# Loading a node table's rows by one register load, and bond rows and indices for two supers at a time

## What was changed

One helper call loads the first rows of a super's four pieces into registers, without run-time bounds checks, in place of four checked loads. Bond rows and near indices are fetched for two supers by one set of transfers (two for the bonds, one for the indices) with semaphores per pair of slots, and the queue waits once per pair, for the products of the later of the two supers that held the slots, in place of a wait on the spreads and one on the products per super. Table rows are still fetched per super.

```diff
         TABLE_SLOTS = 4
-        index_loaded = [sem(name(f"index_loaded{i}")) for i in range(TABLE_SLOTS)]
-        bond_loaded = [sem(name(f"bond_loaded{i}")) for i in range(TABLE_SLOTS)]
+        index_loaded = [sem(name(f"index_loaded{i}")) for i in range(2)]
+        bond_loaded = [sem(name(f"bond_loaded{i}")) for i in range(2)]
...
+        PAIR_SLOTS = TABLE_SLOTS // 2
+        bonds = sb(ctx, name("bonds"), [128, PAIR_SLOTS, 2, GROUP], F32R)
...
-        def load_rows(engine, s, slot, pieces):
-
-            first_rows = [engine.value_load(piece_first[0:1, bass.ds(s * PIECES + w, 1)], min_val=0, max_val=(N - 1) * ROW) for w in pieces]
+        def load_rows(engine, queue, s, slot, pieces):
+
+            _, first_rows = nc.values_load_multi_w_load_instructions(
+                piece_first[0:1, bass.ds(s * PIECES + pieces.start, len(pieces))], engines=[queue], min_val=0, max_val=(N - 1) * ROW,
+                skip_runtime_bounds_check_because="a dst is below N")
             for w, row in zip(pieces, first_rows):
                 engine.dma_start(table_rows[:, slot, w, :, :], edge_table[bass.ds(row, CLOSE_ROWS), :].rearrange("(p c) d -> p c d", c=CLOSE_CHUNKS)
                                  ).then_inc(table_loaded[slot], 16)
 
         def sync_close(sp):
-            def body(s, slot):
+            def edges(s, pair):
+
                 start = s * SUPER if isinstance(s, int) else sp.snap(s * SUPER)
-                second = start + GROUP if isinstance(s, int) else sp.snap(s * SUPER + GROUP)
-                if not early(s, EARLY_SUPERS) and slot == 0:
+                if not early(s, EARLY_SUPERS) and pair == 0:
                     sp.wait_ge(chunk_stored, s * (32 // CHUNK_SUPERS) - 32 * (EARLY_SUPERS // CHUNK_SUPERS - 1))
                     sp.sem_inc(slot_free, 1)
                 if not early(s, TABLE_SLOTS):
-                    sp.wait_ge(spread_done, s * CLOSE_CHUNKS - (TABLE_SLOTS - 1) * CLOSE_CHUNKS)
+                    sp.wait_ge(product_done, s * CLOSE_CHUNKS - (TABLE_SLOTS - 2) * CLOSE_CHUNKS)
                     sp.sem_inc(slot_free, 1)
-                for k, at in enumerate((start, second)):
-                    sp.dma_start(bonds[k * HALF_ROWS:k * HALF_ROWS + SPLIT * BOND, slot, :].bitcast(F32), bond_parts_dram[:, bass.ds(at, GROUP)]
-                                 ).then_inc(bond_loaded[slot], 16)
-                if not early(s, TABLE_SLOTS):
-                    sp.wait_ge(product_done, s * CLOSE_CHUNKS - (TABLE_SLOTS - 1) * CLOSE_CHUNKS)
-                    sp.sem_inc(slot_free, 1)
-                sp.dma_start(near[:, slot, :], row_table[ROWS_DST_NEAR:ROWS_DST_NEAR + 1, bass.ds(start, SUPER)].partition_broadcast(128)).then_inc(index_loaded[slot], 16)
+                parts = bond_parts_dram[:, bass.ds(start, 2 * SUPER)].rearrange("b (s k e) -> b k s e", s=2, k=SUPER_GROUPS)
+                for k in range(SUPER_GROUPS):
+                    sp.dma_start(bonds[k * HALF_ROWS:k * HALF_ROWS + SPLIT * BOND, pair, :, :].bitcast(F32), parts[:, k, :, :]).then_inc(bond_loaded[pair], 16)
+                sp.dma_start(near[:, pair * 2:pair * 2 + 2, :], row_table[ROWS_DST_NEAR:ROWS_DST_NEAR + 1, bass.ds(start, 2 * SUPER)].partition_broadcast(128)
+                             ).then_inc(index_loaded[pair], 16)
+
+            def body(s, slot):
+                if slot % 2 == 0:
+                    edges(s, slot // 2)
                 if not early(s, TABLE_SLOTS):
                     sp.wait_ge(turned_done, s * CLOSE_CHUNKS - (TABLE_SLOTS - 1) * CLOSE_CHUNKS)
                     sp.sem_inc(slot_free, 1)
-                load_rows(sp, s, slot, range(PIECES))
+                load_rows(sp, mybir.EngineType.SP, s, slot, range(PIECES))
 
             fourfold_loop(sp, body, first=EARLY_SUPERS // TABLE_SLOTS)
 
...
-                dve.wait_ge(index_loaded[slot], rounds(s, slot) * 16)
+                dve.wait_ge(index_loaded[slot // 2], rounds(s, slot) * 16)
...
-                    last = nc.tensor.matmul(spread_ps[:, SUPER_GROUPS * c + k, 0:GROUP], spread_close_sb[rows, c, :], bonds[rows, slot, :],
+                    last = nc.tensor.matmul(spread_ps[:, SUPER_GROUPS * c + k, 0:GROUP], spread_close_sb[rows, c, :], bonds[rows, slot // 2, slot % 2, :],
...
-                pe.wait_ge(bond_loaded[slot], rounds(s, slot) * 16 * SUPER_GROUPS)
+                pe.wait_ge(bond_loaded[slot // 2], rounds(s, slot) * 16 * SUPER_GROUPS)
```

## The computation

```python
def _L0_gnn_ref(atom_features, bond_features, pair_indices, kernel, bias):
    edge_mats = (bond_features @ kernel + bias).reshape(e, d, d)      # e = 100000, d = 32, 16 bond features
    neighbors = atom_features[pair_indices[:, 1]]
    transformed = jnp.einsum('eij,ej->ei', edge_mats, neighbors)
    return jax.ops.segment_sum(transformed, pair_indices[:, 0], num_segments=n_atoms)
...
x = _layernorm(x + _L0_gnn_ref(x, edge_attr_16, edge_index_t, ...), axis=-1)
x = _layernorm(x + _L1_gnn_ref(x, edge_attr_16, ..., src, dst), axis=-1)
```

## Where the time went without the edit

| | |
|---|---|
| median of 3 runs | 2198.82 us (2197.88 to 2203.44) |
| profiled execution | 2199.1 us, span 2196.7 us |
| busy in the span: PE / DVE / ACT / POOL | 87% / 69% / 51% / 26% |
| products of the message stage (L816), x300 | 367.9 us busy, 1254 ns each; 333.7 us idle before them |
| spreads (L875), x600 matmuls | 234.8 us busy; 148.4 us idle before them |
| contractions (L882), x2400 matmuls | 159.2 + 158.7 us busy |

### One profiled run, no edit

One profiled execution on the slowest core, in us unless ns is written; L12 is line 12 of the kernel. 1 busy time (PEld: TensorE's weight loads), 2 busy tenths in 40 slices (PEclk: granted clock), 3 DMA queues, 4 the chain that ended last, 5 costly groups with the idle time before them and its releaser, 6 DMA issues. The chain is left out here.

```text
span 2196.7 us, 39624 instructions
## 1 busy us (share of the span) xinstructions
PE 1906.5 (87%) x10950; PEld 1316.1 (60%) x10951; DVE 1524.0 (69%) x1740; ACT 1110.0 (51%) x1631; POOL 569.7 (26%) x444
## 2 busy tenths in 40 slices
PE   3388888888888889999999999599999999999875
PEld 3122222222222279999999999466666666666664
DVE  3255555555555589999999997476777677777685
ACT  3011111111111169999999998265666566666662
POOL 1000000000000000000000000488888888888200
PEclk9999999999999999999999999699999999999755
DMA  8444444444444400000000000344434444444100
GB/s 213 117 117 112 112 111 110 110 110 111 111 110 111 99 6 0 0 0 0 0 0 0 0 0 1 70 99 90 99 91 100 90 96 94 99 90 94 21 0 8
DMA packets 154538, 153.91 MB, mean 70 GB/s; under 512 B 97419, under 2 KB 141655, under 8 KB 154374
## 3 DMA queue, kind: packets, MB, share of 16 engines
q1 hardware_dynamic: 122638, 118.79, 21.8%
q10 hardware_dynamic: 12664, 24.63, 4.0%
q0 software_dynamic: 19200, 10.07, 3.3%
HBM read 130.75 MB, written 22.18 MB: 70 GB/s over the span
## 5 line engine op out<-in xcount | busy, mean ns | idle before, releaser
L816 DVE SCALAR_TENSOR_TENSOR product_m<-near_m,close_node,spread_ps_m 128x1000 f32<-128x1000 int16 x300 | 367.9, 1254 | 333.7 <-DMA near_m<-row_table 253.1
L1117 PE MATMUL src_sums_ps<-src_place,src_masked 125*128 125x400 f32 x3200 | 581.6, 344 | 5.7 <-DVE src_place L1078 5.7
L1117 PEld LDWEIGHTS src_sums_ps<-src_place,src_masked 125*128 125x128 f32 x3200 | 581.2, 188 | 6.5 <-DVE src_masked L1071 6.4
L1361 POOL DMA_INDIRECT node_rows_m<-hidden_table,src_id_m x400 | 524.8, 1312 | 121.8 <-issue 114.8
L1382 DVE TENSOR_SCALAR pick_m<-index_m,node_id 128x1000 fp32r<-128x1000 int16 x550 | 423.8, 822 | 185.6 <-PE gather_ps_m L1513 173.8
L1513 PE MATMUL gather_ps_m<-pick_m,pair_parts 128*128 128x500 f32 x1300 | 390.7, 416 | 9.0 <-DVE pick_m L1382 9.0
L875 PE MATMUL spread_ps_m<-bonds_m,spread_close_sb 33*128 33x500 f32 x600 | 234.8, 780 | 148.4 <-DMA bonds_m<-bond_parts_dram 148.0
L875 PEld LDWEIGHTS spread_ps_m<-bonds_m,spread_close_sb 33*128 33x128 f32 x600 | 86.4, 284 | 390.1 <-issue 248.3
L1039 ACT ACTIVATE src_place<-node_iota,src_quarter_col 125x800 fp32r<-125x800 int16 x300 | 287.7, 959 | 53.3 <-PE src_sums_ps L1117 53.2
L1078 DVE TENSOR_SCALAR src_place<-node_iota,src_quarter_col 125x800 fp32r<-125x800 int16 x500 | 298.9, 632 | 10.0 <-PE src_sums_ps L1117 2.5
L1513 PEld LDWEIGHTS gather_ps_m<-pick_m,pair_parts 128*128 128x128 f32 x1300 | 224.8, 191 | 96.3 <-issue 33.3
(11 more groups left out here) (144 smaller groups left out, 1430.3 us busy)
## 6 DMA issues: line engine op xcount, KB each, us to landing
near_m<-row_table SPq DMA_DIRECT2D x100, 250.0 KB, 3.2
table_rows_m<-edge_table SPq DMA_DIRECT2D x400, 48.0 KB, 1.8
bonds_m<-bond_parts_dram SPq DMA_DIRECT2D x200, 62.5 KB, 1.9
index_m<-row_table SPq DMA_DIRECT2D x50, 250.0 KB
bond_m<-bond_parts_dram SPq DMA_DIRECT2D x100, 125.0 KB
bond_m<-bond_parts_dram SPq DMA_DIRECT2D x200, 62.5 KB
mask_m<-half_table SPq DMA_DIRECT2D x100, 125.0 KB, 3.0
edge_table<-edge_rows ACTq DMA_DIRECT2D x5, 1360.0 KB, 12.4
```

Source lines behind the costliest of these rows:

```text
L816: nc.vector.scalar_tensor_tensor(out=by_group(product[:, slot % 2, c, :]), in0=by_group(near[:, slot, :]), scalar=close_node[:, c:c + 1], ...
L1117: last = nc.tensor.matmul(sums_ps[:, a, b, 0:HALF_QUARTER], masked[:, slot, t, 2 * a:2 * a + 2, :].rearrange("p q c -> p (q c)"), place[:, ...
L1361: pool.indirect_dma_start(node_rows[:, slot, t, :], None, hidden_table, bass.IndirectOffsetOnAxis(src_id[:, at:at + 1], 0)).then_inc(rows_ ...
```

## Measured

Run time went down by 4.5%.

The changed kernel takes 2100.72 us (median, 2097.9 to 2101.2) against 2198.4 us (2197.88 to 2203.44): ratio 0.9548, 95% interval 0.9532 to 0.9565. The profiled execution has a span of 2099.2 us. The time lies inside the range of 2098 to 2140 us, 3 us above its lower end; the forecast of 2119 us was 18 us too high.

What follows compares the result with a forecast made beforehand. SyncE's load queue was taken as the limit at 6.9 us a super, then TensorE at 5.9: 88 looped supers gain 88 us, less perhaps 8 for loop edges, about 80, giving 2119 us, range 2098 to 2140.

Steps and rivals of the forecast that it cites:

- SyncE's queue as the limit before the change: First stage: the queue issuing the loads sets the pace, 6.9 us a super, with loads issued just before they are wanted.
- The price of the new register load: SyncE's queue: one load with its register work guessed at 1 us, where the old four cost 2.83 together; a pair about 8 us.
- Two supers per transfer: SyncE's queue: halves bond and near transfers, so 0.85 and 0.35 us are counted once per pair; about 4 us a super.
- The statement that pairs would do even with the old loads: SyncE's queue: even at 2.83 us of register work it would need near 5.8 us a super.
- The size of the gain: Queue's loop, 88 of 100 supers: 88 x (6.9 - 5.9) = 88 us, less perhaps 8 us, about 80 us.
- TensorE's loop edges: TensorE's loop in the first stage: perhaps 8 us taken off the gain, for edges that the old waits hid.
- a super's length minus one wait: TensorE: 6.48 us between first spreads, less 0.58 us waiting for bond rows, gives 5.90 us a super.
- The 12 unrolled supers: First stage, outside the queue's loop of 88 supers: counted as unchanged.
- The way to a slower time: Register loads as dear as before and pair fetches landing late: 7.0 us a super, 2208 us; chance of slower 0.03.

## Afterwards

### Why the prediction was right, and why the gain was larger

**The main cause.** SyncE, which issues every load of the message stage, spent 2.83 us of about 6.9 us per super on four checked register loads of the rows' first indices. One unchecked load of the four cuts that gap to 0.72 us, the queue can issue a super in about 4.4 us, and TensorE, at 5.84 us a super, becomes the limit. Shown: with that load changed alone and all transfers as before, the kernel took 2097.8 us against 2199.1 before, and the full change 2100.7.

**SyncE's queue as the limit before the change** was the first step, read from VectorE's and TensorE's waits for data issued just before, in spite of four slots. It held. With four separate unchecked loads the usual gap was 1.78 us and the kernel took 2125.9 us. There a usual super cost the queue 5.48 us, less than TensorE's 5.84; the mean stayed at 6.1 because of the loop's turn and of one super in four with a long register load. The kernel before has such supers too. Its bond transfers, in SyncE's queue:

```profile
405.78 0.85 SPq L797 DMA_DIRECT2D bonds_m<-bond_parts_dram  x2
...
413.84 0.85 SPq L797 DMA_DIRECT2D bonds_m<-bond_parts_dram  x2
...
420.53 0.85 SPq L797 DMA_DIRECT2D bonds_m<-bond_parts_dram  x2
...
427.06 0.85 SPq L797 DMA_DIRECT2D bonds_m<-bond_parts_dram  x2
```

A usual super cost the queue 6.53 us (420.53 to 427.06), one with a long register load and the turn of the queue's loop 8.06 us (405.78 to 413.84), and the mean was 6.94.

**The price of the new register load** was a guess of 1 us, which gave the queue 8 us a pair. It measured 0.74 us in the gap, and a pair took 6.63 us where the queue had nothing to wait for. Either number is far below TensorE's 11.68 us for two supers.

**Two supers per transfer** counted in the sum as part of the relief. They were not needed. With the checked loads put back and the pairs kept, the kernel took 2153.1 us, so pairing does save 46 us by itself, but with the queue already below TensorE's pace by the new load there was nothing left for it to save. The two gains do not add up: 101 us and 46 us alone, 98 us together.

**The statement that pairs would do even with the old loads** was the step that failed: at 2.83 us of register work per super the queue was put near 5.8 us a super, fast enough for TensorE. With pairs and the old loads VectorE started 94 products in 200 us, 6.38 us a super, and the time of 2153.1 us is above the forecast's range. A usual pair cost the queue 11.90 us, 5.95 a super, so 5.8 was slightly low. The larger part was long register loads in every second pair: in one that took 14.96 us two of the loads took 2398 and 897 ns, where the others take about 265. It did not matter for the forecast, since the load became cheap.

**The size of the gain** was put at 80 us and was 98. A super was taken as 6.9 us before and 5.90 after, with 8 us off for TensorE's loop edges. Measured are 6.94 and 5.84 us, 9 us more over 88 supers, and the edges cost nothing: four supers in a row, a turn of the loop among them, start 5.84 us apart. That a super's length minus one wait gives TensorE's pace was right to within 0.06 us. The 12 unrolled supers, counted as unchanged, gained about 6 us, which a later start of the stage (2.4 us) and the stages behind it (3 us) took back. With one of the two transposes of a super left out, and half of the messages with it, the kernel took 2076.7 us, 24 us less than the changed kernel, so TensorE's instructions do set the pace now.

**The way to a slower time**, register loads as dear as before and pairs landing too late, did not come about in the changed kernel: the near indices of a pair land 3.9 us after their issue (median; 3.2 for a single super before), and no product waits for them in the loop, because the queue is nearly two supers ahead (indices issued at 405.10 us serve the product at 415.84). With pairs and the old loads both halves of it were there, as products waited 80 us for near indices between 100 and 650 us; the kernel was still 46 us faster than before.

The Trainium skill, page "Trainium Kernel Development and Optimization", section "Key Constraints", says that issuing DMAs from several engines only saves the sequencer's issue time. That issue time can be the limit by itself is what these runs show: the DMA engines were busy for a share of 0.45 before the change, and the kernel became 101 us faster by less register work on the issuing engine, with the same transfers.

### What to carry to other kernels

When loads arrive just in time although several slots are free, add up what the issuing engine does for one turn, the gaps between its transfers included: register loads and their checks stand there, and are not listed as busy. Look at several turns, since one turn in four can be much longer than the usual one. Load neighbouring indices together and prove the bound instead of checking it at run time. Before adding a second relief to the same queue, ask what the next limit is: here the first already reached TensorE's 5.84 us, and the second had nothing left to give.

### What was not expected of the hardware

A register load of four values took a median of 298 to 299 ns, one of a single value 264 to 272 ns (medians by kernel): four cost hardly more than one. The check of a load cost as much again, 0.26 us. The kernel before has two register operations (46 to 155 ns) and an assertion (18 ns) per load, the kernel without checks one register operation (46 to 51 ns), so the check is the longer register operation and the assertion. The Trainium skill, page "DMA: Bandwidth & Descriptors", section "Latency and other measured facts", gives about 600 ns as the floor of a tensor_load; these traces have 262 ns, and the measurement decides. The distance from one checked load to the next, 0.63 us (four loads, the first at 400.9 and the last at 402.8 us), is near that figure, but more than half of it is not the load.

In kernels with four loads a super, one load now and then took far longer: up to 1371 ns in the kernel before, 2073 ns without checks, 2479 ns with pairs and checked loads. In the kernel before, from 200 to 300 us, it came four times (1000 to 1233 ns), each time as ScalarE issued its two stores of bond parts. The last of the four, from the view of line L781 and from ScalarE's timeline:

```profile
L781 SPq TENSOR_LOAD <-piece_first x6: 263/266/1233, 290.9 to 298.1; - x6
...
296.74 0.65 ACTq L854 DMA_DIRECT2D bond_parts_dram<-chunk_high_m  x1
297.54 0.62 ACTq L854 DMA_DIRECT2D bond_parts_dram<-chunk_low_m  x1
```

In the kernel with the new load and the old transfers no register load took over 305 ns from 112 us on (one took 1137 ns before that, at 108.4 us, after stores at 104.74 and 105.46), but four row transfers issued beside such stores (409.02, stores at 408.56 and 409.36) took 3.33 us in place of 1.90. That the stores are the cause is not shown: no kernel ran without them or with them moved.
